# Between the loops of a two-layer transformer on one core: weight splits moved into the loops, gates on VectorE, value chunks ahead of the norms, high halves first

## The diff under test

- GpSimd splits the value weights of the next attention in the last two pairs of the loop before, the MLP's up weights in the first pair of cross-attention, and the next attention's first pair weights between the last two head scalings. It no longer gates: VectorE gates all eight hidden tiles of each half.
- At the end of attention, four pairs of half 0 are projected before the inverse is awaited, the sums of the last pair go ahead of the other four, and the last `weigh` comes behind half 0's projection.
- The turns wait tile by tile (`xn_ready`). Ten value chunks of cross-attention stand ahead of its first key projection, and fewer behind. ScalarE signals `h_hi` by itself; in self-attention and the MLP the two products with the high half of the data go first, and the product with `h_lo` after its own wait. The MLP's down-projection goes by hidden tile, each after its own gate.
- The first norm is made of all eight tiles at once; 14 transposes of the identity, whose output nothing reads, stand ahead of the first turn. The last layer computes no norm for a layer behind it.
- Outside TensorE, the loop over the two layers is unrolled in Python, so offsets and wait counts there are constants.

```diff
+            def split_wv(L, kind, part):
+                k_rows = P if kind == "self" else ctx_width
+                n = att_n(L, kind)
+                at = slice(part * 512, (part + 1) * 512)
+                pool.wait_ge(wv_loaded, (n + 1) * 32)
+                pool.wait_ge(v_made, n * v_chunks + 1)
+                split(wv_hi[0:k_rows, at], wv_lo[0:k_rows, at], wv_raw[0:k_rows, at],
+                      (wv_link, n * 2 + part + 1), wv_split)
...
-            def pair_body(L, kind, i, first, splits):
+            def pair_body(L, kind, i, first, between):
                 n = pair_n(L, kind, i)
                 add_keys(n, 0, first)
                 add_keys(n, 1, first)
+                if first and kind == "cross":
+                    split_up(L)
                 if not first:
                     scale_heads(n - 1, i - 1, 0)
                 add_keys(n, 2, first)
-                if splits:
-                    split_pair(L, kind, i + 2)
+                between()
                 add_keys(n, 3, first)
                 if not first:
                     scale_heads(n - 1, i - 1, 1)
             def attention(L, kind):
-                k_rows = P if kind == "self" else ctx_width
-                n = att_n(L, kind)
-                pool.wait_ge(wv_loaded, (n + 1) * 32)
-                pool.wait_ge(v_made, n * v_chunks + 1)
-                pool.sem_inc(pool_held, 1)
-                for part in range(2):
-                    at = slice(part * 512, (part + 1) * 512)
-                    split(wv_hi[0:k_rows, at], wv_lo[0:k_rows, at], wv_raw[0:k_rows, at],
-                          L * links_layer + (ATT[kind] * links_att + part + 1), wv_split)
-                pool.wait_ge(wqk_loaded, (n + 1) * 64)
-                split_pair(L, kind, 0)
+                after = (L, "cross") if kind == "self" else (L + 1, "self")
+                more = after[0] < layers
                 for c in range(halves):
                     add_row(L, kind, c)
                 split_pair(L, kind, 1)
-                pair_body(L, kind, 0, True, True)
+                pair_body(L, kind, 0, True, lambda: split_pair(L, kind, 2))
                 with pool.Fori(1, pairs - 2) as i:
-                    pair_body(L, kind, i, False, True)
-                for i in (pairs - 2, pairs - 1):
-                    pair_body(L, kind, i, False, False)
-                for c in range(halves):
-                    scale_heads(pair_n(L, kind, pairs - 1), pairs - 1, c)
+                    pair_body(L, kind, i, False, lambda: split_pair(L, kind, i + 2))
+                for part, i in enumerate((pairs - 2, pairs - 1)):
+                    pair_body(L, kind, i, False, lambda: split_wv(*after, part) if more else None)
+                last = pair_n(L, kind, pairs - 1)
+                scale_heads(last, pairs - 1, 0)
+                if more:
+                    pool.wait_ge(wqk_loaded, (att_n(*after) + 1) * 64)
+                    split_pair(*after, 0)
+                scale_heads(last, pairs - 1, 1)
...
-                pool.wait_ge(w_up_loaded, (L + 1) * 32)
-                pool.wait_ge(w_down_used, L * halves + 1)
-                pool.sem_inc(pool_held, 1)
-                split(w_up_hi[:], w_up_lo[:], w_up_raw[:], (L + 1) * links_layer, w_up_split)
                 for c in range(halves):
                     add_row(L, "mlp", c)
-                    for f in range(gated_by_pool):
-                        j = c * hidden_tiles + f
-                        pool.wait_ge(up_out, L * (halves * gated_by_pool) + (c * gated_by_pool + f + 1))
-                        pool.tensor_tensor(hidden_t[:, f, half_cols(c)], hidden_t[:, f, half_cols(c)],
-                                           gate[:, j % 4, :], ALU.mult).then_inc(hidden_done_pool, 1)
...
+            def product_high(out_ap, data_still, data, weights):
+                for k, w in enumerate((weights[1], weights[0])):
+                    st, mv = (data[0], w) if data_still else (w, data[0])
+                    nc.tensor.matmul(out_ap, st, mv, start=(k == 0), stop=False, skip_group_check=True)
+            def product_low(out_ap, data_still, data, weights):
+                st, mv = (data[1], weights[0]) if data_still else (weights[0], data[1])
+                return nc.tensor.matmul(out_ap, st, mv, start=False, stop=True, skip_group_check=True)
...
             def turn_norm(L, kind, c):
-                pe.wait_ge(ln_link, ln_n(L, kind, c) * LN_LINKS + LN_LINKS)
                 for j, t in enumerate(half_tiles(c)):
+                    pe.wait_ge(xn_ready, ln_n(L, kind, c) * tiles_half + (j + 1))
                     last = nc.tensor.transpose(score_bank[c][:, j * P:(j + 1) * P], xn[:, t, :], ident[:])
                 last.then_inc(ln_turned, 1)
...
-                    product(v_bank(j),
-                            (s_hi[0:k_rows, at], s_lo[0:k_rows, at]),
-                            (wv_hi[0:k_rows, to], wv_lo[0:k_rows, to])).then_inc(v_made, 1)
+                    product_high(*operands(j))
+                    if low_ready is None:
+                        product_low(*operands(j)).then_inc(v_made, 1)
+                if low_ready is not None:
+                    pe.wait_ge(*low_ready)
+                    for j in chunks:
+                        product_low(*operands(j)).then_inc(v_made, 1)
...
+            def begin_self(L):
+                kind = "self"
                 n = att_n(L, kind)
                 first = pair_n(L, kind, 0)
+                turn_norm(L, kind, 0)
+                pe.wait_ge(h_hi_ready, ln_n(L, kind, 0) + 1)
+                project_v(L, kind, range(0, 4), (h_ready, ln_n(L, kind, 0) + 1))
+                project_v(L, kind, range(4, 6))
+                pe.wait_ge(ctx_ready, halves)
                 project_qk(kind, first, K0, False)
+                turn_norm(L, kind, 1)
                 project_qk(kind, first, Q0, False)
+                project_v(L, kind, range(6, 8))
                 pe.wait_ge(h_full_ready, ln_n(L, kind, 1) + 1)
                 score_rows(first, 0, True)
+                project_v(L, kind, range(8, 12), (h_ready, ln_n(L, kind, 1) + 1))
                 pe.wait_ge(qk_lo_out, proj_n(first, Q0) + 1)
                 project_qk(kind, first, K1, False)
                 project_qk(kind, first, Q1, False)
                 score_rows(first, 1)
+                project_v(L, kind, range(12, 16))
+            def begin_cross(L):
+                kind = "cross"
+                n = att_n(L, kind)
+                first = pair_n(L, kind, 0)
+                project_v(L, kind, range(0, 10))
+                project_qk(kind, first, K0, False)
+                pe.wait_ge(h_ready, ln_n(L, kind, 0) + 1)
+                project_qk(kind, first, Q0, False)
+                turn_norm(L, kind, 1)
+                project_v(L, kind, range(10, 12))
+                pe.wait_ge(h_full_ready, ln_n(L, kind, 1) + 1)
+                score_rows(first, 0, True)
+                project_v(L, kind, range(12, 14))
+                pe.wait_ge(qk_lo_out, proj_n(first, Q0) + 1)
+                project_qk(kind, first, K1, False)
+                pe.wait_ge(h_ready, ln_n(L, kind, 1) + 1)
+                project_qk(kind, first, Q1, False)
+                score_rows(first, 1)
+                project_v(L, kind, range(14, 16))
...
-                weigh(last, 0, "scores")
+                weigh_visit(last, 0, "scores")
                 pe.wait_ge(wo_loaded, (n + 1) * 32)
+                project_out(L, kind, 0, range(0, pairs // 2))
                 pe.wait_ge(inverted, visit_n(last, 0) + 1)
-                pe.wait_ge(heads_scaled, visit_n(last, 0) + 1)
-                project_out(L, kind, 0, (0, 1))
-                weigh(last, 1, "all scores")
-                project_out(L, kind, 0, range(2, pairs))
+                sum_keys(last, 1)
+                project_out(L, kind, 0, range(pairs // 2, pairs))
+                pe.wait_ge(heads_out_done, visit_n(last, 1))
+                weigh(last, 1)
                 project_out(L, kind, 1, range(0, pairs - 1))
...
+                pe.wait_ge(h_hi_ready, ln_n(L, "mlp", c) + 1)
+                for which in (1, 0):
+                    bank_free(0, which)
+                    product_high(*operands(0, which))
                 pe.wait_ge(h_ready, ln_n(L, "mlp", c) + 1)
+                for which in (1, 0):
+                    product_low(*operands(0, which)).then_inc((up_made, gate_made)[which], 1)
...
+                    pe.wait_ge(*gated(L, c * hidden_tiles + f))
+                    for j, t in enumerate(half_tiles(c)):
                         m = nc.tensor.matmul(down_bank[c][:, j * P:(j + 1) * P],
                                              hidden_t[:, f, t * P:(t + 1) * P], w_down_sb[:, f, :],
-                                             start=(f == 0), stop=(f == hidden_tiles - 1))
-                if some_tiles[-1] % tiles_half == tiles_half - 1:
-                    m.then_inc(w_down_used, 1)
```

(204 more changed lines are left out.)

227 lines of the change are left out of this document (90 added, 137 removed).

## What the kernel has to compute

```python
def layer(x, context, ...):
    h = layernorm(x, g1, b1)
    x = attn(h, h, Wq1, Wk1, Wv1, Wo1, bo1) + x
    h = layernorm(x, g2, b2)
    x = attn(h, context, Wq2, Wk2, Wv2, Wo2, bo2) + x
    h = layernorm(x, g3, b3)
    a, gate = split(h @ Wp + bp, 2)          # 512 + 512
    return a * gelu(gate) @ W2 + b2 + x

def attn(x, ctx, Wq, Wk, Wv, Wo, bo):        # q, k, v: 16 heads x 64
    p = softmax(q @ k.T * 64 ** -0.5)
    return (p @ v).merge_heads() @ Wo + bo
```

## Baseline

| | |
|---|---|
| time, median of 3 (lowest to highest) | 703.2 us (702.25 to 703.83) |
| profiled execution: time, span | 704.93 us, 702.7 us |
| TensorE matmul / weight load busy, share of the span | 90% / 72% |
| VectorE, ScalarE, GpSimd busy | 65%, 43%, 49% |
| mean granted TensorE clock | 0.963 |
| chain that ended last, by engine | PE 76%, DVE 10%, issue 5%, SP queue 3%, ACT 3% |

### One profiled run, no edit

How to read it: one execution, slowest core, us unless ns; L and a number is a source line. 1 busy time by engine, 2 the same in 40 slices (tenths; PEclk the granted TensorE clock), 3 DMA queues, 4 the chain that set the end, 5 groups by cost and what they waited for, 6 DMA issues and landing times.

```text
span 702.7 us, 17682 instructions
## 1 busy us (share of the span) xinstructions
PE 629.7 (90%) x6241; PEld 506.4 (72%) x6241; DVE 453.3 (65%) x682; ACT 302.8 (43%) x427; POOL 341.8 (49%) x409
## 2 busy tenths in 40 slices
PE   5799999978899999887677999999879999997886
PEld 4577878768677777676665787877767777775775
DVE  5467777727677777527634777775276777774555
ACT  3445555412545454413343555554053545453133
POOL 5136566534256756524510556665242575655331
PEclk9999999999999999998889999999999999999988
DMA  5013342330113422320001133333200132223000
GB/s 165 15 27 98 104 115 80 96 93 7 31 35 101 110 70 80 103 75 0 1 3 31 31 100 115 94 87 100 74 16 16 44 111 70 80 71 83 24 1 30
DMA packets 70875, 45.45 MB, mean 65 GB/s; under 512 B 11120, under 2 KB 67440, under 8 KB 70832
## 3 DMA queue, kind: packets, MB, share of 16 engines
q1 hardware_dynamic: 69568, 44.08, 22.2%
q10 hardware_dynamic: 1184, 0.41, 0.2%
q0 software_dynamic: 80, 0.39, 0.2%
HBM read 10.76 MB, written 0.52 MB: 16 GB/s over the span
## 4 chain that ended last, share of the span: by engine, by line
PE 76%; DVE 10%; issue 5%; SPq 3%; ACT 3%; DMA 1%; POOL 1%; DVEq 0%; ACTq 0%; POOLq 0%
PE pv L609 15%; PE score_t L549 13%; PE score L534 6%; PE score_t L595 5%; PE score L653 5%; PE pv L480 4%; PE score_t L580 3%; SPq L304 3%; PE score_t L567 3%; PE score_t L480 3%; PE score_t L481 2%; PE score_t L482 2%; PE pv L481 2%; PE proj L480 2%; PE pv L482 2%
## 5 line engine op out<-in xcount | busy, mean ns | idle before, releaser
L407 POOL TENSOR_TENSOR key_sum<-probs_t 128x512 f32<-128x512 f32 x128 | 163.9, 1283 | 169.2 <-ACT probs_t L819 166.2
L989 DVE TENSOR_REDUCE neg_max<-score 128x4 fp32r<-128x1024 f32 x128 | 156.0, 1219 | 56.5 <-PE score L534 56.5
L819 ACT ACTIVATE probs_t<-score_t 128x1024 f32<-128x1024 f32 x128 | 130.0, 1022 | 119.5 <-PE score_t L567 119.5
L997 DVE RECIPROCAL inv_rows<-score_t 128x256 f32<-128x256 f32 x64 | 112.5, 1758 | 72.2 <-PE score_t L595 72.2
L609 PE MATMUL pv<-probs_t,v_pair 128*64 128x256 f32 x1024 | 125.0, 386 | 0.0
L417 POOL TENSOR_TENSOR heads_t<-heads_t,inv_wide 128x512 f32 (+1 forms) x64 | 82.2, 1284 | 57.2 <-DMA inv_wide<-inv_rows 49.2
L609 PEld LDWEIGHTS pv<-probs_t,v_pair 128*64 128x64 f32 x1024 | 68.0, 137 | 41.2 <-issue 13.2
L825 ACT ACTIVATE heads_t<-pv 128x512 f32 (+1 forms) x64 | 38.3, 598 | 130.1 <-PE pv L609 130.1
L549 PE MATMUL score_t<-q_hi,k_lo 64*128 64x256 f32 x512 | 77.0, 294 | 2.4 <-ACT probs_t L819 2.0
L653 PE MATMUL score<-wo_sb,heads_t 128*128 128x128 f32 x512 | 64.4, 289 | 12.8 <-POOL heads_t L417 12.8
L653 PEld LDWEIGHTS score<-wo_sb,heads_t 128*128 128x128 f32 x512 | 62.1, 202 | 16.0 <-issue 16.0
(11 more groups left out here) (103 smaller groups left out, 1003.6 us busy)
## 6 DMA issues: line engine op xcount, KB each, us to landing
v_pair<-v_sb SPq DMA_DIRECT2D x64, 256.0 KB, 2.7
inv_wide<-inv_rows SPq DMA_DIRECT2D x512, 32.0 KB, 1.9
wq_raw<-in_wq_dram SPq DMA_DIRECT2D x8, 256.0 KB, 3.5
wo_sb<-in_wo_dram SPq DMA_DIRECT2D x8, 256.0 KB, 3.2
wv_raw<-in_wv_self_dram SPq DMA_DIRECT2D x4, 256.0 KB, 4.1
wk_raw<-in_wk_self_dram SPq DMA_DIRECT2D x4, 256.0 KB, 5.2
w_up_raw<-in_w_up_dram SPq DMA_DIRECT2D x4, 256.0 KB, 3.2
wv_raw<-in_wv_cross_dram SPq DMA_DIRECT2D x4, 192.0 KB, 2.7
```

Of the source, the lines that this page charges most:

```text
L407: pool.tensor_tensor(key_sum[:, b], p[:, :, 0, :], p[:, :, 1, :], ALU.add).then_inc(key_summed, 1)
L819: nc.scalar.activation(probs_t[:, b].rearrange("p h k q -> p (h k q)"), score_t[:, (b % 2) * 1024:(b % 2 + 1) * 1024], ACT.Exp).then_inc(e ...
L989: nc.vector.tensor_reduce(neg_max[:, b, :], score[:].rearrange("p (u k) -> p u k", k=seq), AX.X, ALU.max, negate=True).then_inc(maxed, 1)
L997: nc.vector.reciprocal(inv_rows[:, c, :], score_t_bank[0][:, 0:2 * P]).then_inc(inverted, 1)
```

## Expected

Loops were TensorE-bound and left alone; about 298 us outside was bound by dependent steps around the norms. From 703: 40 us of waits and 13 of clock off, 3 added, about 653; predicted 652 us, 8 in 10 between 636 and 670.

## Timing with the edit

Change in run time: -5.9%.

The changed kernel takes 661.7 us (median of four, 660.7 to 661.9) against 703.1 us: the ratio is 0.9409, 95% interval 0.9392 to 0.9425, so 41.4 us less. The profiled execution took 660.66 us with a span of 658.7 us, at a mean granted clock of 0.982 (0.963 before).

The account below looks back on a forecast made before the run.

Parts of the forecast that it names:

- Waits, forecast 40 us gone: TensorE's waits outside the four loops, with the norm chain's shortening and the issue gap: about 40 us gone in all.
- the wait for scaled heads: At four ends of attention: 12.8 us, filled with four pairs of ready projections, should vanish.
- Waits for the low half: TensorE's 11.3 us: about 8 should go, since two of three products need only the high half.
- for gates (7.7, forecast 6): TensorE's 7.7 us of waiting on gates: about 6 should go.
- the 12.4 us on normed rows: TensorE waiting for normed rows: about half should go, as half 0's norm runs under the last values.
- Half 0's early projection: Half 0 is projected before the last values, so its norm runs under them; about half of 12.4 us goes.
- Small norm steps beside GpSimd: Norm chain: a 1.24 us tiny step shrinks without GpSimd's splits and gates; with the issue gap, 7 us in MLP and start.
- The gap of issue ahead of the next self-attention: The 2.82 us issue gap there should close; with shorter norm steps, 7 us in the MLP and the start.
- The clock: Lowered clock in the stretches outside the loops costs about 26 us; with shorter idle stretches half may return, 13 us.
- The loops: Inside the four loops TensorE's order stays; GpSimd's splits there add perhaps 3 us of new waits.
- The strongest way to the other side: GpSimd's splits delay key sums and heads 3 us in loops' first and last pairs; waits move to second half's norm: 706 us.

## Afterwards

### Why the prediction was right, and which terms were off

The forecast was 652 us (636 to 670) and faster; 661.7 us was measured. **The main cause of the 41.4 us: between the loops TensorE waits much less.** Its idle time there fell from 65.3 to 26.7 us, and the time at the 1.2 GHz level from 52.4 to 23.9 us, with 11.4 us less matmul time for nearly the same matmuls. Three groups of parts were tried by runs. Putting the old order back at the starts of attention and MLP, with every product waiting for the low half, cost 16.8 us (13.5 us of it idle time). Putting GpSimd's splits and gates and the old end of attention back together cost 14.2 us (10.1 us of it idle time). Unrolling the layer loops of three engines in the kernel before, alone, gave 5.4 us (3 to 12).

These sum to 36 us, but they are no breakdown of the 41.4. With the old order back, the two stretches ahead of the self loops lost 14.2 us where the whole change had gained 9.5. In the two MLPs the change gained 19.6 us (idle time from 10.8 to 0.4 us, low clock from 18.2 us to none), and no run gave back more than 7.3 of it, with GpSimd's work put back. From the ends of attention to the next loop or MLP it gained 20.7 us, and no run gave back more than 4.9. So some 12 us in the MLPs and 16 us at the ends have their idle time and clock as a shown cause, but not the part of the change that removed them. The down-projection by hidden tile, VectorE's order in the MLP, the turns tile by tile, the one norm at the beginning and the norm that the last layer drops weren't tried alone.

- *Waits, forecast 40 us gone; measured 38.5 us less idle time.* The sum held in part by luck: the wait for scaled heads kept 9.0 us that were to go, and two waits that the forecast had not counted fell by 9.9 us, `h_full` by 6.4 and the copies of the last values by 3.5. Waits for the low half (11.3 us, forecast 8 gone) and for gates (7.7, forecast 6) vanished. Of the 12.4 us on normed rows half was to go, 10.4 went.
- *"The wait for scaled heads, 12.8 us, should vanish": wrong, 9.0 us stayed.* Four ready pairs do go ahead of it, but the early order then asks for the last pair's heads of half 0 as well, which the old order reached later: all four waits now stand ahead of that last pair, where before they stood ahead of the first. So half 0's projection ended only 1.4 to 2.3 us earlier. With the old end of attention put back alone, the kernel took 659.1 us, no more than with the new one; it idled 3.3 us more, but spent 10 us less at the low clock.
- *Half 0's early projection was given as the reason for the shorter wait on normed rows; it is one of two that stand in for each other, for a part of the wait.* With GpSimd's splits and gates back where they stood the kernel took 666.8 us, with the old end of attention 659.1 us, with both 675.9 us. Alone they seemed worth 5 us and nothing, together 14.2 us; in idle time 2.8, 3.3 and 10.1 us, and in the executions at the changed kernel's granted clock 6 to 7, 2 and 13 us. At the four ends the wait for normed rows was 9.2 us before, none in the changed kernel and with either part undone, and 4.6 us with both undone. What removed the other half was not tried. GpSimd's quiet shortens half 0's norm from some 8.2 to between 5.2 and 6.1 us, the new order starts it up to 2.3 us earlier, and with either the rows are ready in time.
- *Small norm steps beside GpSimd, forecast to shrink: right.* Steps of up to 2.2 us fell to 0.17 us, but for three of 1.1 us. In the first MLP the gates wait behind such a chain: with GpSimd's work back this stretch took 25.9 instead of 19.3 us, in the second MLP, which has no next norm, 20.1 instead of 19.3 us.
- *The gap of issue ahead of the next self-attention (2.8 us), forecast to close: half right.* It was VectorE's layer branch, and unrolling alone took 3.6 us out of that stretch. A wait of 2.6 us for nothing that the profile shows stands in that place now, on TensorE, whose own layer loop the change leaves as it is. An instruction of that loop's line ends it, at 336.24 us; that the whole of it is the loop's turn is argued, not shown.
- *The clock, forecast 13 us back; measured 11.4 us less matmul time outside the loops.*
- *The loops, forecast 3 us longer from GpSimd's splits: 5.9 us, and not from the splits.* With the splits back outside, the same waits stood inside the loops. The forecast took TensorE's order inside the loops as left alone, and it was not quite: in each first pair, whose rows of scores now stand elsewhere, TensorE waits 1.14 instead of 0.51 us for an exponential and 0.61 us for the maxima; that is about 0.9 us of length in each of four loops. The other 2.4 us are waits for the copy of `v_pair` at the end of two loops. The next attention's key weights are now loaded in the same pair as its query weights, right ahead of that copy in the one queue, as the issues of the changed kernel show (start us, us, what):

```profile
283.39 0.59 SPq L252 DMA_DIRECT2D wk_raw<-in_wk_self_dram  x1
284.02 0.43 SPq L245 DMA_DIRECT2D wq_raw<-in_wq_dram  x1
284.49 0.67 SPq L303 DMA_DIRECT2D v_pair<-v_sb  x1
```

The copy landed 5.5 us after its issue, where the median of all such copies is 2.7 us. A run with the key weights a pair later wasn't made, and the queue isn't the only candidate: unrolling alone, with the key weights where they were, showed one such wait of 0.7 us.

The strongest way to the other side, 706 us with delayed key sums and freed waits that only move on, did not come: GpSimd had room in the loops (72.1 us busy of the 111 us of the first cross loop, its splits included), and of the freed waits that for scaled heads was the main one to move on.

The 14 turns of the identity were not tried alone. The trace shows that they did not help the first products: they ended at 9.4 us and the clock rose at 8.6 us (ahead of that there is no clock record, so the 1.00 of the first row is not measured throughout), but TensorE then mostly waited for normed rows, and the first value products ran at the low clock: it fell at 12.0 us and rose again at 18.8 us, where in the kernel before it rose at 15.4 us (length, busy us by engine, granted clock, DMA):

```profile
5.00:9.00 4.00, 3.81 (x20) 3.74 (x21) 2.68 (x21) 1.18 (x2) 0.00 (x0) 1.00 1.00 310
9.00:12.00 3.00, 1.07 (x6) 0.45 (x4) 2.82 (x8) 0.00 (x0) 1.94 (x3) 1.00 0.68 262
12.00:15.50 3.50, 2.33 (x5) 1.52 (x6) 3.50 (x8) 1.45 (x2) 3.06 (x6) 0.50 0.00 1
```

### What to carry to other kernels

Undoing one part at a time undercounts parts that shorten the same wait: here two parts looked worth 5 us and nothing, and were worth 14 us together; undo both before calling one useless. Compare idle time and granted clock beside the times, since the clock's scatter made a part of that gap. Give TensorE the products whose operands come first and let only the last one wait for the late operand. Keep GpSimd's bulk work away from chains of tiny dependent VectorE steps, and look inside a loop, too, at what an earlier load may push back in its queue.

### What the runs showed of the hardware

A VectorE step on 4 numbers per partition, 0.15 to 0.17 us alone, took 0.5 to 1.25 us beside a GpSimd copy or subtraction (up to 2.2 us in the kernel before), and ended within 0.03 us of GpSimd's end in each long row shown. This held for steps with one input in SBUF (`rstd`, 1.25 us) and with two (1.12 us). The Trainium skill says it in "SBUF — State Buffer", section "Who interferes with whom": the port pair that the two engines share is an exclusive lock held for a whole instruction, and the loser blocks, where the VectorE instruction has two SBUF inputs or runs in a two-port mode. The trace agrees, by these ends; which mode the step with one input ran in, no run shows.

From the kernel before to the changed one the time at the low clock fell with TensorE's idle time (52.4 to 23.9 us, 65.3 to 26.7 us), but between variants of the changed kernel it went its own way: with the old end of attention back, TensorE idled 3.3 us more outside the loops than in the changed kernel, yet the profiled execution spent 13.7 us at the low level there against 23.9 us.
